# Four blocks on one core: batch 1's features and values of the last attention move into the attention's first six units

### What does this kernel compute?

```python
mod = jax.nn.silu(c) @ w_adaln + b_adaln
sh_msa, sc_msa, g_msa, sh_mlp, sc_mlp, g_mlp = jnp.split(mod, 6, axis=-1)
h = _modulate(_ln(x), sh_msa, sc_msa)
qkv = (h @ w_qkv + b_qkv).reshape(B, N, 3, nh, hd).transpose(2, 0, 3, 1, 4)
q, k, v = (qkv[0], qkv[1], qkv[2])
attn = jax.nn.softmax(jnp.einsum('bhqd,bhkd->bhqk', q, k) * hd ** (-0.5), axis=-1)
o = jnp.einsum('bhqk,bhkd->bhqd', attn, v).transpose(0, 2, 1, 3).reshape(B, N, C)
x = x + g_msa[:, None, :] * (o @ w_proj + b_proj)
# then: norm, router, 4 experts of width 576, weighted sum, residual
```

### What does the change do?

The norm, the transposes and the features of batch 1 no longer stand ahead of the last attention. Its norm comes at the end of unit 1, its transposes, tails and main rows at the end of unit 2. The values of token pairs 2 and 3 (batch 1) are computed in units 4 and 5, no longer in units 2 and 3. The wait of the value products for those values moves to batch 1's first group. The first attention (n = 0) keeps its order.

```diff
+VALUES_AT = [{0: 0, 1: 1, 2: 2, 3: 3}, None, {0: 0, 1: 1, 4: 2, 5: 3}]
 # TensorE, pv_mm
-                    if i == 0:
-                        for pair in range(T // 2):
+                    if i % NG == 0:
+                        for pair in range(i // 2, i // 2 + 2):
                             evacuated(pe, ("v", n, pair))
 # TensorE, attention_mm, end of unit u
-                    if u < T // 2:
-                        value_mm(n, s, u)
+                    if u in VALUES_AT[n]:
+                        value_mm(n, s, VALUES_AT[n][u])
+                    if n == NL - 1 and u == 2:
+                        feature_rows(s, 1, 0)
+                        feature_tails(s, 1, 1)
 # TensorE, ahead of the last attention
-            to_features(s)
+            to_features(s, [0])
 # VectorE, attention, end of unit u
+                    if n == NL - 1 and u == 1:
+                        normalise(1, by_pool=True)
+                    if n == NL - 1 and u == 2:
+                        mains(s, n, 0, [1])
 # VectorE, ahead of the last attention
-            for half in range(B):
-                normalise(half, by_pool=True)
-            mains(s, n, 0)
+            normalise(0, by_pool=True)
+            mains(s, n, 0, [0])
 # ScalarE, attention, end of unit u
-                    if u < T // 2:
-                        job = ("v", n, u)
+                    if n == NL - 1 and u == 2:
+                        tails(s, n, 0, [1])
+                    if u in VALUES_AT[n]:
+                        pair = VALUES_AT[n][u]
+                        job = ("v", n, pair)
 # ScalarE, ahead of the last attention
-            tails(s, n, 0)
+            tails(s, n, 0, [0])
```

More of the change, by code:

```diff
@@ L1577, in attention @@
                         high(n, g + 1, part == 1)
-                    if u < T // 2:
-                        job = ("v", n, u)
+                    if n == NL - 1 and u == 2:
[3 more added lines that the diff above has]
+                        job = ("v", n, pair)
                         o = full(act, job)
-                        act.activation(Vh[:, 2 * u:2 * u + 2, :, 0:10].rearrange("p t h d -> p (t h) d"),
+                        act.activation(Vh[:, 2 * pair:2 * pair + 2, :, 0:10].rearrange("p t h d -> p (t h) d"),
                                        o[:, 0:320].rearrange("p (h d) -> p h d", d=10), ACT.Copy).then_inc(empty(job), 1)
```

### What did one profiled run look like?

How to read it: one execution, slowest core, us unless ns; L and a number is a source line. 1 busy time by engine, 2 the same in 40 slices (tenths; PEclk the granted TensorE clock), 3 DMA queues, 4 the chain that set the end, 5 groups by cost and what they waited for, 6 DMA issues and landing times.

```text
span 645.3 us, 8646 instructions
## 1 busy us (share of the span) xinstructions
PE 551.9 (86%) x2841; PEld 350.1 (54%) x2841; DVE 430.6 (67%) x944; ACT 310.8 (48%) x438; POOL 296.3 (46%) x660
## 2 busy tenths in 40 slices
PE   3889999999997967877673856789999997999997
PEld 3654555556455654657443536545555553577666
DVE  7598888896356999788441646698888882342212
ACT  2538777777734424223441302357667666522221
POOL 4787588878758878777647101321111100101000
PEclk9999999999997987975586965799999999999999
DMA  8100500000220000000440000000000000000000
GB/s 221 56 8 25 170 7 5 6 5 6 79 99 6 3 4 2 3 2 2 100 197 0 1 0 2 0 0 1 1 2 1 1 2 0 1 1 1 18 1 18
DMA packets 16810, 17.07 MB, mean 26 GB/s; under 512 B 11952, under 2 KB 14752, under 8 KB 16288
## 3 DMA queue, kind: packets, MB, share of 16 engines
q10 hardware_dynamic: 3904, 14.49, 7.1%
q1 hardware_dynamic: 12864, 2.05, 1.7%
HBM read 14.84 MB, written 0.59 MB: 24 GB/s over the span
## 4 chain that ended last, share of the span: by engine, by line
PE 37%; POOL 36%; DMA 9%; issue 8%; DVE 6%; ACT 2%; SPq 1%; POOLq 0%; DVEq 0%; ACTq 0%
DMA prow<-gv 9%; PE psum L610 8%; POOL inv L1783 7%; PE psum L594 6%; POOL hop L1800 6%; PE psum L570 5%; PE psum L558 5%; PE psum L542 4%; POOL hop L1801 4%; POOL outer L1802 4%; POOL hop L1799 3%; POOL outer L1784 3%; PE psum L358 3%; POOL hop L1786 3%; POOL gv L1803 2%
## 5 line engine op out<-in xcount | busy, mean ns | idle before, releaser
L1178 DVE TENSOR_REDUCE nmx<-psum 128x1 f32<-128x512 f32 x256 | 172.5, 689 | 29.3 <-PE psum L570 26.5
L1568 ACT ACTIVATE ws<-psum 128x1024 f32<-128x1024 f32 x128 | 130.1, 1023 | 49.2 <-PE psum L542 47.5
L570 PE MATMUL psum<-km,q 128*128 128x512 f32 x256 | 110.2, 443 | 6.4 <-DVE q L1158 3.1
L570 PEld LDWEIGHTS psum<-km,q 128*128 128x128 f32 x256 | 48.2, 191 | 73.3 <-DVE nmx L1178 34.6
L542 PE MATMUL psum<-q,km 128*128 128x512 f32 x256 | 82.3, 404 | 1.1 <-ACT ws L1568 1.1
L1637 ACT ACTIVATE G<-psum 128x512 f32<-128x512 f32 (+1 forms) x60 | 35.8, 596 | 89.0 <-PE psum L358 88.9
L558 PE MATMUL psum<-ws 128*32 128x512 f32 x512 | 68.2, 604 | 3.7 <-ACT ws L1568 2.5
L358 PE MATMUL psum<-tB,WB 96*128 96x512 f32 (+1 forms) x92 | 70.2, 763 | 0.0
L610 PE MATMUL psum<-W,G 128*128 128x144 f32 (+1 forms) x480 | 65.4, 295 | 0.7 <-DVE tA L1084 0.7
L1758 POOL TENSOR_SCALAR km<-k_tmp,neg_lo 128x512 fp32r<-128x512 f32 x16 | 25.1, 1567 | 88.4 <-DVE k_tmp L1158 87.6
L610 PEld LDWEIGHTS psum<-W,G 128*128 128x128 f32 (+1 forms) x480 | 62.9, 196 | 2.0 <-issue 1.3
(11 more groups left out here) (241 smaller groups left out, 908.4 us busy)
## 6 DMA issues: line engine op xcount, KB each, us to landing
ws<-in_skew_w ACTq DMA_DIRECT2D x1, 2048.0 KB, 8.1
WA<-in_wa ACTq DMA_DIRECT2D x1, 1818.0 KB, 14.2
W<-in_w ACTq DMA_DIRECT2D x1, 1440.0 KB, 16.7
ws<-in_wb ACTq DMA_DIRECT2D x1, 1363.5 KB, 8.7
G<-in_ada ACTq DMA_DIRECT2D x2, 592.0 KB, 8.3
WA<-in_wa ACTq DMA_DIRECT2D x1, 952.0 KB, 7.7
W<-in_w ACTq DMA_DIRECT2D x2, 360.0 KB, 10.0
W<-in_wb ACTq DMA_DIRECT2D x1, 714.0 KB, 5.5
```

Of the source, the lines that this page charges most:

```text
L570: pe.matmul(o, q1[:, i % 2, qt * 128:(qt + 1) * 128], km[:, i % 3, c, :], start=True, stop=True).then_inc(filled[k], 1)
L1178: dve.tensor_reduce(nmx[:, g % 2, part * 4 + c:part * 4 + c + 1], o, AX.X, ALU.max, negate=True).then_inc(empty(job), 1)
L1568: act.activation(Pb[:, buf], psum[:, 2 * pr:2 * pr + 2, :], ACT.Exp, scale=float(D) ** -0.5).then_inc(empty(job), 1)
```

### How long did it take before?

| | before |
|---|---|
| median of 3 runs | 650.53 us |
| the profiled execution's own time | 647.12 us |
| its span | 645.3 us |
| mean granted clock of TensorE | 0.915 |
| TensorE busy | 551.9 us (86%) |
| VectorE busy | 430.6 us (67%) |
| ScalarE busy | 310.8 us (48%) |
| GpSimd busy | 296.3 us (46%) |

### What did the forecast say?

Batch 0's chain was taken to bound the start of the last attention, in-order VectorE the first units, TensorE from unit 6. Terms -0.1 + 2 - 1.5 + 3.8 + 0.5 = 4.7 us on 650.5 gave 655.2 us, range 650.8 to 658.5.

### Did it help?

Slower: a run takes 0.77% more time than it did.

The changed kernel takes 655.06 us (median of 20 runs, 649.50 to 663.78) against 649.56 us for the kernel before in the same sessions (20 runs, 645.02 to 653.77). The ratio is 1.0077, with a 95% interval of 1.0048 to 1.0106: on 650 us that is 5.0 us slower, 3.1 to 6.9. The ratio compares fast runs alone, so four of the changed kernel's runs, at 659.25 us and more, are in the median and not in the ratio. The forecast was 655.2 us.

What follows compares the result with a forecast made beforehand.

Steps and rivals of the forecast that it cites:

- What is taken away in front of the attention gains at most 0.1 us: Ahead of the last attention batch 0's chain sets the end; removing batch 1's work makes the first product at most 0.1 us earlier.
- The first products run at half clock, 2 us later, and 1.5 us come back: Idle TensorE ahead of the attention: first products partly at half clock, plus 2 us; shorter half-clock stretch around 410, minus 1.5.
- The norm and the features cost VectorE 1 + 3 us, 3.8 together: VectorE, in order: norm at unit 1's end shows about 1 us, features at unit 2's end about 3; together 3.8.
- the clock behind unit 1: Half clock in the units: the sum held only 1.5 us back around 410 us, no cost for further stretches.
- The values in units 4 and 5 add 0.5 us: Batch 1's values, some 0.9 us of TensorE each in units 4 and 5, partly replace freed slots: plus 0.5 us.
- From unit 6 on nothing comes back: From unit 6 on TensorE is full, so nothing of the 3.8 us lost on VectorE comes back.
- The way to the other side: Clock rises early, no fall around 408 (3.4 us back), VectorE's idle time swallows most work: about 649 us; over 0.2% faster, 0.10.

### Why the prediction held, and which of its steps missed

The change takes batch 1's norm, transposes and features away from in front of the last attention and does them on VectorE, TensorE and ScalarE between the first units; it is 0.77% slower, 5.0 us by the times (3.1 to 6.9), and 6.9 us in the two profiled executions, counted from the rotation's first product to the end.

**The main cause** is VectorE's order. It works off its list in order, and in the first units its reductions of the maxima pace the attention. In the changed kernel it does batch 1's norm in front of unit 2 and, at the end of unit 2, main rows of 0.81 us, a wait of 1.29 us for ScalarE's second tail, and a correction of 0.68 us, while TensorE has filled its four banks and waits 2.9 us. With batch 1's features left out altogether, unit 4 (a unit's time is the start of its first reduction) began 5.1 us earlier than in the changed kernel. A kernel with the features in, and with dummy transposes in the gaps of TensorE, had the same clock as the one with the features left out; between these two it is 3.4 us: 0.7 us for the norm and 2.7 us from unit 2 to unit 4 (10.05 against 7.34). The dummy transposes delayed nothing there, as TensorE still waited 0.90 and 1.30 us for VectorE behind them. With the gaps filled and VectorE's two instructions moved behind unit 3, where they wait for nothing, that stretch took 9.40 us, also at full clock. So of the 2.7 us the wait is 0.65 us, the two instructions are 1.6 us, and TensorE's eight transposes ahead of unit 3's products 0.5 us. The rest of the 5.1 us, 1.7 us, came in that execution from TensorE's half clock. By the times, leaving the features out brought the ratio from 1.0077 to 1.0035, some 2.7 of the 5.0 us, with intervals that overlap; the finer shares rest on the timelines.

**"What is taken away in front of the attention gains at most 0.1 us": right.** The first key product waited for batch 0's tails and correction before (0.92 us) and after (2.62 us). It started 13.87 us from the rotation's first product before, and at 13.86 and 13.87 us in the two executions without batch 1's work in front whose clock was at half there too. In the four others, the changed kernel's among them, it started at 13.40 us, as the clock was full for 3.4 us in the rotation. With batch 1's work left out everywhere, the kernel took 649.79 us against 647.29 us before, a ratio of 1.0035 (1.0000 to 1.0070): removing the work bought nothing.

**"The first products run at half clock, 2 us later, and 1.5 us come back": right.** In the two executions with the rotation at half clock, as before, unit 0 began at 20.8 us, 2.5 us later than before (18.4), and of that 1.5 and 1.7 us were back at unit 1 (23.9 and 23.8 against 23.0). In the changed kernel's own execution unit 0 began 1.3 us later (19.7), and 0.7 us of that were back at unit 1, whose first reduction starts 23.6 us from the rotation (408.70 - 385.06) against 23.0 us (410.74 - 387.76): 0.7 us net, where 0.4 us stood with the 0.1 us above. The stretch at half clock around 410 was not shorter there, 6.8 us before and after; it lay earlier. The Trainium skill's page "TensorE: Matmul & The Clock Gate" says under "What's actually happening" that the chip's observation of TensorE's activity runs freely and doesn't start with the kernel, so the point of the transition varies; the traces agree: of the six executions with the same order ahead of the attention, four show the clock rise 3.4 us behind the rotation's first product, and two only 23.2 and 23.5 us behind it.

**"The norm and the features cost VectorE 1 + 3 us, 3.8 together": right in place, and near in size at full clock.** As written, 1 and 3 make 4, not 3.8. The norm showed as 0.7 us (unit 2 went from 1.4 us behind to 0.7 us behind when it was left out). The features cost 2.7 us at full clock. In the changed kernel's own execution, where unit 2 ran in part at half clock, they made the way from unit 2 to unit 3 7.9 us long (36.90 - 28.98) where it was 4.1 us before (31.64 - 27.55); with the clock kept full it was 6.3 us, and with the features left out 3.7 us.

**The step that missed is the clock behind unit 1.** The forecast put the clock's price ahead of the attention and stopped there, so further stretches at half clock between the later units stood at nothing. The stall it had just put into units 1 to 3 makes new gaps on TensorE, 413.7 to 415.5 and 420.5 to 423.5. The clock fell behind the first and inside the second, and TensorE was at half speed in 415.8 to 419.2 and 422.6 to 429.4, while before it was at full speed from 414.3 on. In the profiled execution that is about 1.6 us in unit 2 (7.9 against 6.3) and 0.7 us after unit 4 began (106.4 us to the last maxima against 105.7 us in two executions at full clock). That the stall makes the clock fall is likely and not shown: with only the values moved, and no stall, the clock also fell once more in one execution, from 420.5 to 423.9. How much of it a typical run pays stays open. Filling the gaps with transposes kept the clock up in one of three profiled executions, and the times didn't get better (ratios of 1.0124, 1.0134 and, with the wait removed as well, 1.0084 against the change's 1.0077), so "the clock costs 2.4 us" is read from single traces and not shown by the times.

**"The values in units 4 and 5 add 0.5 us": 0.4 us in the traces, nothing in the times.** From unit 4 to the last maxima, two kernels with the late values and the clock full took 105.7 us, the kernel before 104.9 us, 0.8 us less. But units 2 and 3 without these values took 0.4 us less (7.34 against 7.74 us from unit 2 to unit 4). Moving the values alone, with the features left in front, gave a ratio of 0.9989 (0.9953 to 1.0025).

**"From unit 6 on nothing comes back": right.** Unit 6 began 6.9 us later than before, the last maxima came 6.9 us later, and from there to the end both kernels took 117.4 us.

**Part of the number is luck.** In the two profiled executions the 6.9 us are 0.7 in front of unit 1, 0.7 for the norm, 2.7 for the features, 0.4 for the values and 2.4 for the clock that the forecast left out. The forecast of 4.7 us came nearer to the 5.0 us of the times than to this sum. And 655.2 us lies so close to 655.06 us because 4.7 us were put on 650.5 us, the median of three runs, while the kernel before took 649.56 us in the later ones and the medians differ by 5.5 us.

**The way to the other side**, that the clock would no longer fall around 408 and VectorE's idle time would swallow the new work, didn't happen: the clock fell at 405.5, and VectorE's idle time swallowed 0.6 us of the norm's 1.4 us and none of the features' stretch.

Removing VectorE's wait by moving the main rows and the correction to the end of unit 3 brought 3.0 us in the trace, 1.1 us of it between units 2 and 4 where the edit acts, yet a ratio of 1.0082 (1.0044 to 1.0120) in the times. With intervals of this width the times tell the change from the kernel before, but not from its variants; which share of the 5.0 us is wait and which is work rests on the timelines.

### What carries over to other kernels?

Work in front of a pipelined loop that already lies in the shadow of another chain is free there; ask what the loop's first instruction waits for before moving it. Such work can even help: without batch 1's transposes in front, unit 0 began 1.3 to 2.5 us later, as TensorE's clock rose later. Put into the loop, it costs up to its full length on an in-order engine that paces the loop (here 1.6 us for 1.5 us of main rows and correction, 0.7 us for 1.4 us of norm), plus the wait in it. Issuing the consumer a step later than its producers on other engines saved 0.65 us in the traces at full clock, which the times don't show. And price what the stall may do to the other engines: here a gap of 1.8 us on TensorE was followed by 3.4 us at half clock, and one of 2.9 us had 6.8 us at half clock begin inside it.

### What did the runs show of the hardware?

- The granted clock can rise with nothing but transposes just before it. In the kernel before, TensorE had done nothing but 16 transposes from 397.04 on, behind 3.5 us of idle time, when the clock rose from 0.50 within the window from 400 to 401; with only the values moved it rose at 400.0 behind the same 16. The Trainium skill's page "TensorE: Matmul & The Clock Gate" says in "Part 4: PE-mode transpose" that full clock doesn't engage for transposes; these traces disagree, and the measurement decides. With 8 such transposes and 8 fillers behind them, 16 in all from 400.74 to 404.4, another execution stayed at 0.50 until the window from 408 to 409, so they don't raise it each time.
- The same work meets the clock's changes at different places. Of six executions with the same order ahead of the attention, four had the clock full for 3.4 us during the rotation's products and two had it at half until 23.2 and 23.5 us behind the rotation's first product; unit 0 began at 19.7 in the four and at 20.8 in the two.
- The expert stage, which no kernel here touched, ran at half clock from about 555 to 562 in one profiled execution and took 3.3 us more (120.7 against 117.4 us); in the seven others it didn't.
- The part ahead of the rotation, the same in all eight kernels, ended between 385.06 and 392.91 us. A difference of spans is of little use here unless it is counted from a point behind it.
